# Expert rows gathered by an inverse permutation instead of scattered to a buffer

## The edit

The buffer `dispatched`, its zero fill, the reloads and the scatter are gone. In the second and third attention, in each of the first four steps, a group of eight columns of slots is worked on: VectorE compares each slot's block number and its row in the block with the numbers 0, 1, 2, ... (ones and zeros in bf16), multiplies the former by the tile number of the slot, ScalarE multiplies it by the token's number in its tile, and TensorE multiplies the transposed row ones by both. VectorE sums the eight groups to a table of the token of every buffer row; unused rows get token 0. GpSimd gathers each tile's rows from `xn_rows` by that table, 128 rows at a time, for the first tile in the block of the attentions, and then two tiles ahead, once the tile in the same buffer has been transposed. GpSimd's loop over the expert tiles is written out.

```diff
+def fetch_rows(pool, s, xn_rows, tile):
+    for part in range(tile.parts):
+        token = s.row_tokens[:, ds(tile.block + part, 1)]
+        pool.indirect_dma_start(out=rows_part(s, tile, part), out_offset=None, in_=xn_rows,
+                                in_offset=bass.IndirectOffsetOnAxis(ap=token, axis=0)
+                                ).then_inc(s.rows_loaded[tile.parity], 16)
...
 # SyncE, attentions
-            sp.dma_start(dispatched.rearrange("(p n) d -> p n d", p=P),
-                         zero[:, :].unsqueeze(1).to_broadcast([P, nz, D])).then_inc(zero_filled, 16)
...
-            for t in range(NT):
-                if t >= 4:
-                    sp.wait_ge(scattered[t % 4], 16 * K * (t // 4))
-                load_rows(t, t % 4)
...
 # GpSimd, attentions
-            for t in range(NT):
-                pool.wait_ge(row_loaded[t % 4], 16 * (t // 4) + 16)
-                for k in range(K):
-                    slot = s.slots[:, K * t + k:K * t + k + 1]
-                    pool.indirect_dma_start(out=dispatched, out_offset=bass.IndirectOffsetOnAxis(ap=slot, axis=0),
-                                            in_=xrow[:, t % 4], in_offset=None).then_inc(scattered[t % 4], 16)
...
+            pool.wait_ge(tabled, 1)
...
+            fetch_rows(pool, s, xn_rows, ExpertTile(s, None, 0))
...
 # TensorE, attentions 1 and 2, steps 0 to 3, ahead of the products with V
+                def add_to_table(group, bank):
+                    pe.wait_ge(tiles_scaled, group + 1)
+                    pe.wait_ge(tokens_scaled, group + 1)
+                    for m in range(GROUP):
+                        mm = pe.matmul(found_in(bank), is_row[:, m, :], token_parts[:, m].rearrange("p h n -> p (h n)"),
+                                       start=(m == 0), stop=(m == GROUP - 1), skip_group_check=True)
+                    mm.then_inc(table_mm, 1)
...
 # ScalarE, after the eviction of the turned probabilities
+                    act.activation(token_parts[:, :, 1, :], is_block[:, :, :], ACT.Copy, scale=token_in_tile[:, 0:1]
+                                   ).then_inc(tokens_scaled, 1)
...
 # VectorE, after the addition of a step; sum_tokens ahead of the addition
+                V.tensor_tensor(is_block[:, :, :], number_b[:, 0:NB].unsqueeze(1).to_broadcast([P, GROUP, NB]),
+                                spread(block_of_slot[:, at], NB), ALU.is_equal).then_inc(block_found, 1)
+                V.tensor_tensor(is_row[:, :, :], number_b[:, :].unsqueeze(1).to_broadcast([P, GROUP, P]),
+                                spread(row_in_block[:, at], P), ALU.is_equal)
+                dve.wait_ge(block_found, group + 1)
+                V.tensor_tensor(token_parts[:, :, 0, :], is_block[:, :, :], spread(tile_of_slot[:, at], NB), ALU.mult
+                                ).then_inc(tiles_scaled, 1)
...
+                    V.tensor_tensor(token_sums[:, :], token_sums[:, :], found_in(bank), ALU.add
+                                    ).then_inc(table_added, 1)
...
+                    if last and a == NS - 2:
+                        tokens_of_rows()
...
 # SyncE and GpSimd, experts
-                    load_rows_of_tile(sp, s, dispatched, tile.row, tile.size, tile.parity)
...
+            def fetch_and_store(tile):
+                later = tile.after_next()
+                if later is not None:
+                    hold(pool, rows_turned, tile.j + 1, passed)
+                    fetch_rows(pool, s, xn_rows, later)
                 if not tile.is_last():
                     hold(pool, y_done, tile.j + 1, passed)
```

More of the change, by code:

```diff
@@ L47, in __init__ @@
         self.MT = sum(self.COUNTS)
+        self.NB = blocks
         self.ROWS = blocks * P
@@ L65, in constants @@
     s.slots = sb("slots", [P, s.NT * s.K], U32)
+    s.row_tokens = sb("row_tokens", [P, s.NB], U32)
     s.gates = sb("gates", [P, s.NT * s.K])
@@ L78, in constants @@
     s.rows_loaded = [ctx.enter_context(nc.semaphore(f"rows_loaded{u}")) for u in range(2)]
-    s.beyond_loaded = [ctx.enter_context(nc.semaphore(f"beyond_loaded{u}")) for u in range(2)]
     s.later_loaded = ctx.enter_context(nc.semaphore("later_loaded"))
@@ L103, in rows_of, with rows_part @@
         first += i + 1
[L106 to L112, removed]
+def rows_part(s, tile, part):
+    return s.rows[:, tile.parity, part] if part < 2 else s.rows_beyond[:, tile.parity, part - 2]
+def fetch_rows(pool, s, xn_rows, tile):
[4 more added lines that the diff above has]
+                                ).then_inc(s.rows_loaded[tile.parity], 16)
 def gather(pool, s, expert_out, b, i):
@@ L130, in load_weights, with norm_route_attend @@
                  W2.rearrange("e (k p) d -> e p k d", p=P)[e]).then_inc(loaded[1], 16)
-def norm_route_attend(nc, s, x, Wq, Wk, Wv, Wr, br, b1, W1, W2, xn_rows, dispatched):
+def norm_route_attend(nc, s, x, Wq, Wk, Wv, Wr, br, b1, W1, W2, xn_rows):
     B, BT, NT, D, DC, E, K, T, MT = s.B, s.BT, s.NT, s.D, s.DC, s.E, s.K, s.T, s.MT
@@ L167, in norm_route_attend @@
         rest = s.shared[:, 0, 3 * DC * D:]
-        logits, zero = rest[:, 0:NT * E], rest[:, NT * E:NT * E + D]
+        logits = rest[:, 0:NT * E]
         R = [s.raw[:, n * NT * E:(n + 1) * NT * E].rearrange("p (t e) -> p t e", e=E) for n in range(12)]
@@ L181, in norm_route_attend @@
         cnt = sb("cnt", [P, MT])
-        xrow = s.rows[:, :, :, :].rearrange("p u s d -> p (u s) d")
+        NB, GROUP = s.NB, 8
+        number_b, token_in_tile = sb("number_b", [P, P], BF16), sb("token_in_tile", [P, 1])
+        tile_of_slot, block_of_slot, row_in_block = (sb(n, [P, NT * K], BF16) for n in (
+            "tile_of_slot", "block_of_slot", "row_in_block"))
+        part_of_slot = sb("part_of_slot", [P, NT * K], I32)
+        is_row, is_block = sb("is_row", [P, GROUP, P], BF16), sb("is_block", [P, GROUP, NB], BF16)
+        token_parts = sb("token_parts", [P, GROUP, 2, NB], BF16)
+        token_sums, token_no = rest[:, NT * E:NT * E + 2 * NB], rest[:, NT * E + 2 * NB:NT * E + 3 * NB]
+        number, tile_of_slot_f = token_sums[:, 0:P], token_no[:, 0:NT * K]
         UNITS = [(0, range(0, BT // 2)), (0, range(BT // 2, BT))] + [
@@ L188, in norm_route_attend @@
         w_loaded, small_loaded = sem("w_loaded"), sem("small_loaded")
-        const_ready, zero_ready, zero_filled = sem("const_ready"), sem("zero_ready"), sem("zero_filled")
+        const_ready, numbers_ready = sem("const_ready"), sem("numbers_ready")
+        block_found, tiles_scaled, tokens_scaled, table_mm, table_added, tabled = (sem(n) for n in (
+            "block_found", "tiles_scaled", "tokens_scaled", "table_mm", "table_added", "tabled"))
         padded = sem("padded")
@@ L202, in norm_route_attend @@
             "centered", "exp_done", "picked", "counted", "routed"))
-        row_loaded = [sem(f"row_loaded{u}") for u in range(4)]
-        scattered = [sem(f"scattered{u}") for u in range(4)]
         xh_ready, xl_ready, proj_mm, proj_hi, proj_lo = s.projecting
@@ L231, in score_columns, with found_in @@
             return ps[:, 2 * (a % 2):2 * (a % 2) + 2, :].rearrange("p h k -> p (h k)")[:, 512 * q:512 * q + (i + 1) * P]
+        def found_in(bank):
+            return ps[:, bank, D:D + 2 * NB]
         block = ctx.enter_context(nc.Block())
@@ L254, in _ @@
                              ).then_inc(xn_stored[b % 2], 16)
-            sp.wait_ge(zero_ready, 1)
-            nz = s.ROWS // P
-            sp.dma_start(dispatched.rearrange("(p n) d -> p n d", p=P),
-                         zero[:, :].unsqueeze(1).to_broadcast([P, nz, D])).then_inc(zero_filled, 16)
             for u in range(2):
                 sp.wait_ge(xn_stored[u], 16 * (B // 2))
-            def load_rows(t, u):
-                sp.dma_start(xrow[:, u], xn_rows[t * P:(t + 1) * P, :]).then_inc(row_loaded[u], 16)
-            for t in range(NT):
-                if t >= 4:
-                    sp.wait_ge(scattered[t % 4], 16 * K * (t // 4))
-                load_rows(t, t % 4)
             sp.wait_ge(routed, 1)
@@ L273, in _ @@
             load_weights(sp, s, W1, W2, e, s.raw, s.raw_loaded)
-            for u in range(4):
-                sp.wait_ge(scattered[u], 16 * K * (NT // 4))
-            load_rows_of_tile(sp, s, dispatched, 0, s.SIZES[0], 0)
         @block.gpsimd
@@ L281, in _ @@
             pool.memset(brc[:, :], 0.0).then_inc(padded, 1)
-            pool.memset(zero[:, :], 0.0).then_inc(zero_ready, 1)
             pool.memset(s.ident[:, :], 0.0).then_inc(const_ready, 1)
@@ L305, in _ @@
                                ).then_inc(wl_ready, 1)
-            pool.wait_ge(routed, 1)
-            pool.wait_ge(zero_filled, 16)
-            for t in range(NT):
-                pool.wait_ge(row_loaded[t % 4], 16 * (t // 4) + 16)
-                for k in range(K):
-                    slot = s.slots[:, K * t + k:K * t + k + 1]
-                    pool.indirect_dma_start(out=dispatched, out_offset=bass.IndirectOffsetOnAxis(ap=slot, axis=0),
```

(95 more changed lines are left out.)

## The program it belongs to

```python
xn = layernorm(x)                                  # 4 x 1024 x 256
x = x + attention(xn, Wq, Wk, Wv) + experts(xn)    # layer 0, causal softmax
...
def experts(x):                                    # 8 experts, two per token
    routing = softmax(x @ Wr + br)
    topk_vals, topk_idx = top_k(routing, 2)
    gate = sum(one_hot(topk_idx, E) * (topk_vals / sum(topk_vals))[..., None], axis=2)
    h = relu(einsum('bsd,edh->ebsh', x, W1) + b1)  # H = 1024
    y = einsum('ebsh,ehd->ebsd', h, W2) + b2
    return einsum('ebsd,bse->bsd', y, gate)
...
xn = layernorm(x)
x = x + linear_attention(xn) + gated_ffn(xn)       # layer 1
```

## Baseline

| | |
|---|---|
| time, median of 3 runs | 918.78 us (918.47 to 920.55) |
| the profiled execution | 920.07 us, span 918.4 us |
| TensorE busy | 876.0 us (95%) |
| VectorE busy | 669.5 us (73%) |
| ScalarE busy | 538.6 us (59%) |
| GpSimd busy | 183.3 us (20%) |
| scatter on GpSimd | 64 indirect transfers, 62.7 us busy |
| zero fill of `dispatched` | 1 transfer, 9,088 KB, 32.1 us to landing |

### Profiler output for the unedited kernel

One profiled execution on the slowest core, in us unless ns is written; L12 is line 12 of the kernel. 1 busy time (PEld: TensorE's weight loads), 2 busy tenths in 40 slices (PEclk: granted clock), 3 DMA queues, 4 the chain that ended last, 5 costly groups with the idle time before them and its releaser, 6 DMA issues. The chain is left out here.

```text
span 918.4 us, 16810 instructions
## 1 busy us (share of the span) xinstructions
PE 876.0 (95%) x5871; PEld 793.7 (86%) x5871; DVE 669.5 (73%) x1287; ACT 538.6 (59%) x995; POOL 183.3 (20%) x198
## 2 busy tenths in 40 slices
PE   3898999899999999999999999998979999999998
PEld 2687989789999999999999999997867987879877
DVE  7687554466777777777878787874778879799764
ACT  3633343365565657575757575754387668577680
POOL 1001777200000000000000000004306154252202
PEclk9898999999999999999999999999999999999999
DMA  8790444493365747383746556522102022030101
GB/s 265 250 317 28 157 144 159 160 306 127 132 207 167 241 132 256 117 276 118 255 145 226 185 188 216 194 87 71 51 1 69 24 72 67 1 108 29 46 1 46
DMA packets 92576, 129.54 MB, mean 141 GB/s; under 512 B 8464, under 2 KB 78544, under 8 KB 92528
## 3 DMA queue, kind: packets, MB, share of 16 engines
q1 hardware_dynamic: 83728, 103.08, 33.8%
q0 software_dynamic: 8800, 25.83, 8.8%
HBM read 93.50 MB, written 35.39 MB: 140 GB/s over the span
## 5 line engine op out<-in xcount | busy, mean ns | idle before, releaser
L1120 ACT ACTIVATE h<-ps,b1T 128x512 f32<-128x512 f32 (+2 forms) x232 | 112.8, 517 | 155.8 <-PE ps L1032 155.7
L1030 PE MATMUL ps<-w2h,hh 128*128 128x256 f32 x568 | 162.7, 286 | 0.0
L1032 PE MATMUL ps<-w2h,hl 128*128 128x256 f32 x568 | 160.7, 283 | 0.0
L1031 PE MATMUL ps<-w2l,hh 128*128 128x256 f32 x568 | 160.7, 283 | 0.0
L1192 DVE TENSOR_TENSOR hl<-h,hh 128x512 fp32r<-128x512 f32 (+1 forms) x160 | 100.8, 630 | 72.1 <-ACT hh L1124 69.9
L1030 PE MATMUL ps<-xTh,w1h 128*128 128x512 f32 (+2 forms) x464 | 149.8, 323 | 2.4 <-DVE xTl L1164 2.4
L1031 PE MATMUL ps<-xTl,w1h 128*128 128x512 f32 (+2 forms) x464 | 150.1, 323 | 0.0
L1032 PE MATMUL ps<-xTh,w1l 128*128 128x512 f32 (+2 forms) x464 | 149.4, 322 | 0.0
L1030 PEld LDWEIGHTS ps<-w2h,hh 128*128 128x128 f32 x568 | 108.7, 191 | 1.9
L1031 PEld LDWEIGHTS ps<-w2l,hh 128*128 128x128 f32 x568 | 108.8, 192 | 1.7
L1032 PEld LDWEIGHTS ps<-w2h,hl 128*128 128x128 f32 x568 | 108.7, 191 | 0.0
(11 more groups left out here) (294 smaller groups left out, 2073.4 us busy)
## 6 DMA issues: line engine op xcount, KB each, us to landing
raw<-in_L_ffn_W SPq DMA_DIRECT2D x30, 1024.0 KB, 7.4
raw_odd<-in_L_ffn_W SPq DMA_DIRECT2D x28, 1024.0 KB, 7.3
dispatched<-shared SPq DMA_DIRECT2D x1, 9088.0 KB, 32.1
expert_out<-y POOLq DMA_DIRECT2D x11, 512.0 KB, 4.3
rows<-dispatched SPq DMA_DIRECT2D x20, 256.0 KB, 4.0
xn_rows<-raw SPq DMA_DIRECT2D x4, 1024.0 KB, 5.3
rows<-xn_rows SPq DMA_DIRECT2D x32, 128.0 KB, 2.0
b2row<-in_L_ffn_b SPq DMA_DIRECT2D x29, 128.0 KB, 3.7
```

Of the source, the lines that this page charges most:

```text
L1030: pe.matmul(out, ah, bh, start=start, stop=False, skip_group_check=True)
L1031: pe.matmul(out, ah, bl, start=False, stop=False, skip_group_check=True)
L1032: return pe.matmul(out, al, bh, start=False, stop=stop, skip_group_check=True)
L1120: op = act.activation(h32[:, at, cols], ps[:, slot, cols], ACT.Relu, bias=s.b1T[:, ds(e * HC + w * tile.chunks + n, 1)])
```

## A guess before measuring

The prediction took TensorE as the limit in the attentions and summed 918.8 + 5 (products) + 2 (stalls) + 2.5 (later gathers) to about 928 us, range 920.5 to 936, with 0.84 for slower by over 0.2%.

## Measured

The kernel now needs 2.7% more time.

The changed kernel takes 943.67 us (942.25 to 945.6) against 918.65 us before: 1.0271 times as long, 95% interval 1.0258 to 1.0284. The profiled execution has a span of 942.1 us against 918.4 us.

What follows compares the result with a forecast made beforehand.

Steps and rivals of the forecast that it cites:

- What bounds the kernel: Middle of the attentions: TensorE sets the pace, busy for 10.00 of 10.00 us, with no room for added products.
- VectorE's work: Attention steps with a group: compares, a multiplication and a sum, about 2.9 us in a step of some 5 us.
- its waits take most of this, and I allow 2 us of stalls in all: Attention steps with a group: VectorE's waits absorb most of its 2.9 us of added work; 2 us of stalls remain.
- The products: Attentions, on TensorE: 64 added products of 142 columns at 0.06 to 0.09 us cost 4 to 6 us; 5 summed.
- The end of the attentions: Before the experts: the last gather lands near 183.6 us, against transposes that began at 181.1 us; 2.5 us more.
- The scatter's removal buys nothing: Attentions: zero fill, scatter on GpSimd (86.0 to 167.0 us) and reloads are hidden beside TensorE; removing them gains nothing.

Runs made afterwards that it cites:

- the gathers alone: Against the kernel before: rows gathered by a constant table of spread tokens, at the changed kernel's places, without ones and zeros, products or sums; 922.96 us, ratio 1.0036.

## Review

### Why the prediction was wrong

**The main cause.** The making of the ones and zeros on VectorE, where the change puts it, costs 18 us of the 25. With the products and the gathers kept, and the ones and zeros made only once, the kernel took 925.61 us against 943.67 us. With all of the work kept, on the same engines, but moved behind VectorE's row maxima, into its wait for ScalarE, it took 927.37 us: 16.3 us came back by the place in the order. A part of this is that TensorE gets its operands earlier: made one step ahead, but still in front of the row maxima, they gave back 6.6 us (937.11 us); the other 9.7 us came only with the place in the wait. Both of these kernels have two buffers for the ones and zeros; in the change, with one, no instruction waits for the buffer to come free, so the second one alone has no wait to take away. ScalarE's part of the work, 0.77 us per group, moved along and was not tried by itself. But after the change, in seven of the eight groups, ScalarE waited again after it, 1.8 to 3.0 us, for VectorE's row maxima, so it was not what held the loop up. The rest of the 25 us is about 4.0 us for the gathers and 2.65 us for the products.

**How it acts.** The attention runs in steps. In each, VectorE takes the row maxima of the scores, ScalarE then takes exponentials and evicts the turned probabilities, VectorE subtracts to get their low parts and adds the attention; then comes the next step. The change puts its 2.7 us between the addition and the next row maxima, so ScalarE starts later by as much, less VectorE's wait for scores, and VectorE waits for it just as long as before: 19.7 us against 20.4 us between 100 and 200 us. A round, from the low parts of one step to those of the next, grew from 5.59 to 8.07 us where the next attention's keys are also prepared, and the eight rounds with a group from 40.6 to 60.0 us. TensorE, which could have done its step sooner, stood waiting.

**What bounds the kernel: right before, not after.** The prediction took TensorE as the limit and its added products as the main price. The limit passed to VectorE's round, while VectorE was busy for only 61.97 of 100 us between 100 and 200 us (54.32 before). The Trainium skill ("Perfetto Trace Analysis", Identifying the Most-Contended Engine) says to use occupancy percentage for VectorE and ScalarE; here that would not have named the limit, a chain across two engines, and the measured rounds decide. Its next section, Optimization Strategy, says to look at gaps and at the instruction that ends them; the unchanged wait before the low parts agrees with that.

**VectorE's work: right in size, wrong in effect.** The prediction gave about 2.9 us per group; it measured 0.74 + 1.22 + 0.75 + 0.30 = 3.0 us. The step that failed is the next one, "its waits take most of this, and I allow 2 us of stalls in all". About 18 us came. Of VectorE's two waits in a round only the one for TensorE's scores took up some of the work (10.0 to 5.7 us between 100 and 200 us); the one for ScalarE follows from VectorE's own row maxima and is no room for work placed ahead of them.

**The clock.** TensorE's waits of 2.2 and 3.4 us were followed by stretches at half clock (1.2 instead of 2.4 GHz): after the wait that ended at 114.1 us the granted clock is 0.50 between 116 and 118 us and back at 1.00 after 120 us; after its waits of 0.8 to 1.3 us nothing fell. In the windows of 10 us from 110 to 180 us the clock of 0.83, 0.97, 0.86 and 0.83 makes 5.1 us of full clock missing. The prediction had no such term. How much of the 18 us it makes was not tried by itself: in two of the eight rounds VectorE then waited 1.5 us, and once between the two attentions 2.2 us, for products that had run in part at half clock; in the other six rounds its own work and its wait for ScalarE set the pace. With the ones and zeros in the wait the clock is 1.00 in every window of 10 us from 100 to 180 us. The Trainium skill ("TensorE: Matmul & The Clock Gate", Part 1) says that the default state is throttled and that activity releases it; the trace agrees.

**The products: a little less than forecast.** Forecast 5 us; the products with their sums, over the gathers alone, cost 2.65 us.

**The end of the attentions: right for the first transposes, short for the whole.** Forecast 2.5 us later for the first transposes. From the end of VectorE's last addition to the first transposes it is 203.22 - 200.19 = 3.03 us, against 181.08 - 180.61 = 0.47 us before: 2.6 us more. The gathers alone cost 4.0 us in all. The prediction had nothing for what follows: TensorE, idle for longer at the end of the attentions (3.63 us against 1.46 us ahead of the first transposes), then ran longer at half clock, and with the gathers alone 1.9 us were lost between the first and the last product of the experts' up projection, after the change 0.9 us.

**The scatter's removal buys nothing: right in the attentions that the change fills.** With the gathers alone, which have neither scatter nor zero fill nor the new arithmetic, the kernel is slower than before (922.96 us), and its eight rounds take the same 40.6 us, so nothing was won there by taking them out. Ahead of the second attention it stays open: of the six traces without the scatter, five reach its first low parts 1.7 to 3.6 us earlier than the one trace before (111.22 us) and one 0.2 us later.

### What to carry to other kernels

An engine's wait is room for new work only at the place where the wait stands. If the wait is another engine's time on a result of this one, put the work behind that result and ahead of the wait; in front of it the same instructions lengthen the loop, by all that its other waits don't take up. Before adding work to an engine at half load, add up one round of its loop with the other engine's part in it and compare that with the step of the engine that sets the pace.

### What was not expected of the hardware

The compare of 1,024 bf16 elements took 1.22 us, as long as a float32 subtraction of 1,024 elements (1.23 us): here, with one operand repeated along the row, the smaller type gave no speed. A compare without a repeated operand was not tried. And a block that ends with GpSimd's indirect transfers held all engines for 2.3 us after the last one was issued (200.01 + 0.94 us, transposes at 203.22 us), ScalarE too, which needs none of the rows (203.20 us), though the program has no wait there for the rows to land. The last two gathers took 2.7 us from issue to landing, so their rows were there shortly before; that the block's end waits for them fits this, but was not tested.
